# Same-block scores of two heads in one stationary operand, in blocks of 64 keys, with five score steps a unit

## Chip, cores and metric

The kernel runs on all 8 cores of one Trainium2 chip. Each core works by itself on half of the tokens of one batch (512 of 1024); no core waits for another. The metric is the device time of the slowest core in microseconds; three runs of the kernel before gave 146.84, 147.04 and 147.08, median 147.04.

## The reference, cut to what matters

A two-layer transformer on x of shape (4, 1024, 128). Layer 0 (linear attention and 8 experts) is not touched. Layer 1 normalises its input and adds sparse attention of 16 heads of 8 columns, and a Fourier product. A query sees the 256 strided keys (every fourth token) and the keys of its own block of 64 tokens, both causal:

```python
fmask = jnp.concatenate([mstr, mloc], axis=-1)
fk = jnp.concatenate([k_str (256 strided keys), fk_loc (the 64 keys of the block)], axis=-2)
w = softmax(einsum('bhnqd,bhnkd->bhnqk', fq, fk) * scale + fmask)
o1 = einsum('bhnqk,bhnkd->bhnqd', w, fv)
```

## The kernel before, in words

The 512 queries are 4 tiles of 128. The heads are 4 groups of 4, and a head group with a pair of tiles is a unit: 8 units, u = 0 to 7. The program of every engine walks one list of steps, made by `late_steps` (L105), and does its share of each step in that order; an engine's queue is in order, so a step that waits holds up all later steps of that engine. Steps carry a letter, a unit or head group, and an index:

- K: one piece of the queries or keys of a head group. PE makes it in three products, ACT reads it out twice (L425 to L430), POOL subtracts the two (L726). After the last key piece of a group SP copies the 26 rows of each of its 4 heads into that head's own column range of `kz` (L371), so that other heads' rows there are zero: four copies of 26 x 3072 B on one semaphore a group (`k_rows`).
- V: the value rows of some tiles. PE L1168, ACT L438.
- A: scores with queries on the partitions, two heads and one tile (three products of 256 columns, L1206 to L1208), and their row maxima on DVE (L976, two instructions a step). There are four A steps a unit; the two PSUM pairs alternate, so PE's step A(u,2) waits until DVE has read A(u,0) (L1191). A(1,0) is the first to read `kz` and waits for `k_rows` of group 0 (L1182), A(2,0) for that of group 1.
- N, M: the negative maxima (DVE L984, L986), and their transposition on PE (L1212), added to the queries by DVE (`qm`, L992). The scores of the unit need `qm`.
- S: scores with keys on the partitions, and their exponentials on ACT (L448). Six steps: two same-block ("local") steps of two heads each, two with the core's own strided keys, two with the other half's. A local step is four products of 128 keys by 128 queries, and one product of 512 columns that adds the mask; half of each 128 x 128 square lies between two different blocks and is masked out.
- P: probabilities times values, in three parts (local, own, other), into bank 7, four heads side by side in strips of 32 columns of the array (L1256 to L1261). The operands are plain fp32, for which the trace shows two records a product.
- O, then W or T: ACT copies the sums out (L454), PE transposes them (L1273), DVE divides (L1020, L1022).

During u the list interleaves A(u+1,2), A(u+1,3) of the next unit, the S steps of u, all P of u-1, N and M of u+1, and A(u+2,0), A(u+2,1). Ahead of u = 0 stand the pieces and maxima of unit 0 ("the lead"), with products that nothing reads: 4 ahead of the first maxima (`BUSY`, L1401) and 2 each ahead of A(0,2) and A(0,3) (`BESIDE`, L1193).

Of the kernel before, what the change touches and what calls it, by code (L numbers as in the profile page):

```python
# [36 lines left out]
BUSY, BESIDE = 4, (0, 0, 2, 2)  # L37
# [44 lines left out]
SETS = 2 * len(PARTS)  # L82
# [9 lines left out]
LEAD_MB = (6, 7, 6, 7, 4, 5, 6, 7, 4, 7, 4, 5, 6, 4, 6, 7, 7)  # L92
# [6 lines left out]
V_SLOTS = (((2, 5),), ((5, 6), (0, 2)))  # L99
# [5 lines left out]
def late_steps():  # L105
    steps = [("K", 0, 2), ("K", 1, 2), ("A", 0, 0), ("A", 0, 1), ("V", 0, 1), ("A", 0, 2), ("K", 0, 3), ("A", 0, 3),
             ("K", 1, 3), ("K", 2, 1), ("N", 0, 0), ("A", 1, 0), ("M", 0, 0), ("K", 2, 3), ("A", 1, 1), ("K", 2, 2)]
    ends = [("K", 3, 1), ("K", 3, 2), ("K", 3, 3), ("Y", 0, 1)]
    for u in range(UNITS - 1):
        more = u + 1 < UNITS  # L110
        steps += [("A", u + 1, 2)] * more
        steps += [("S", u, 0)]
        steps += [("A", u + 1, 3)] * more
# [7 lines left out]
        steps += [("S", u, 4)]  # L121
        if u + 2 < UNITS:
            steps += [("A", u + 2, 0), ("S", u, 5), ("A", u + 2, 1)]
        else:
            steps += [("S", u, 5)]
# [3 lines left out]
        [("O", u - 1, 0), ("S", u, 3), ("S", u, 4), ("S", u, 5), ("T", u - 1, 0), ("P", u, 0), ("P", u, 1), ("U", 0, 0),  # L129
# [3 lines left out]
STEPS = late_steps()  # L133
ALL_STEPS = EARLY_STEPS + GAP_STEPS + STEPS
# [11 lines left out]
def score_bank(n):  # L146

    k = n - UNITS * SETS + 2 * len(END_SB)
    if k < 0:
        return SB[n % len(SB)], n - len(SB)  # L150
    return END_SB[k % len(END_SB)], n - len(END_SB) if k >= len(END_SB) - len(SB) else None

# [28 lines left out]
def build(nc, a, out):  # L181
    with ExitStack() as ctx:
# [28 lines left out]
        xnT, z, zs = sb("xnT", [P, TOK]), sb("z", [P, TOK]), sb("zs", [P, TOK])  # L211
# [29 lines left out]
        mloc, mloc_r = sb("mloc", [P, P]), sb("mloc_r", [P, P], F32R)  # L241
        bvT, shift = sb("bvT", [P, P]), sb("shift", [P, D])
        rank, pick, twice = sb("rank", [P, P]), sb("pick", [P, P]), sb("twice", [P, 2])

        vall = sb("vaug", [P, (2 + NO) * NH * (HD + 1) + 32 - HD - 1])
        vaug = vall[:, 0:(2 + NO) * NH * (HD + 1)].rearrange("p (t h e) -> p t h e", t=2 + NO, h=NH)
# [6 lines left out]
        kz0 = sb("kz", [P, GH, KC], F32R)  # L253
        kz12 = W1s[:, 0:2 * KE, :].rearrange("p e n -> p (e n)").rearrange("p (k r c) -> p k r c", k=2, r=GH)
        kz = [kz0[:, :, :], kz12[:, 0, :, :], kz12[:, 1, :, :]]
# [78 lines left out]
        def values_of(tile, h):  # L334
            lo = (tile * NH + h) * (HD + 1)
            return vall[:, lo:lo + 32]
# [4 lines left out]
        def other_half(p):  # L341
            return pair(1 - p)
# [6 lines left out]
        def _(sp):  # L349
# [27 lines left out]
            sp.dma_start(kz[1].bitcast(F32), kz0[:, :, :].bitcast(F32)).then_inc(kz_copied, 16)  # L377
# [12 lines left out]
        def _(act):  # L390
# [22 lines left out]
            def layer1(wk, kind, g, i):  # L413
# [18 lines left out]
                elif kind == "V":  # L432
                    misc_full(act, wk)
                    at = 0
                    act.wait_ge(twice_ready, 2)
                    for lo, hi in V_SLOTS[i]:
                        n = (hi - lo) * D
                        last = S.activation(vaug[:, lo:hi, :, 0:HD], bank[wk.misc()][:, at:at + n]  # L438
                                            .rearrange("p (j h e) -> p j h e", h=NH, e=HD), ACT.Identity,
                                            scale=twice[:, 1:2] if lo else 1.0)  # L440
                        at += n
                    last.then_inc(m_used[wk.misc()], 1)
                elif kind == "S":
                    n = SETS * g + i
                    act.wait_ge(s_ps, n + 1)
                    if n >= 8:
                        act.wait_ge(p_used, (n - 8) // 2 + 1)
                    S.activation(pT[:, n % 8, :], bank[score_bank(n)[0]], ACT.Exp,  # L448
                                 bias=e_["otherm"] if PARTS[i // 2] == "other" else 0.0).then_inc(p_ready, 1)
                elif kind == "O":  # L450
# [3 lines left out]
                    S.activation(onum[:, g % 2, :], bank[OB][:, pair(g % PAIRS)], ACT.Copy).then_inc(on_ready, 1)  # L454
# [66 lines left out]
            for c in range(2):  # L521
                n = width[c]
                for e in range(E):
# [37 lines left out]
                    if c == 0 and e == E - 1:  # L561
# [3 lines left out]
                        S.activation(mloc_r[:, :], mloc[:, :], ACT.Copy).then_inc(identr_ready, 1)  # L565
# [5 lines left out]
                    if c == 1 and e == 1:  # L571
                        act.wait_ge(rank_ps, 1)
                        act.wait_ge(kz_clear, 1)
                        for r in range(GH):
                            S.activation(kz0[:, r, TOK:KC], bank[6][:, 0:P], ACT.Copy)
# [25 lines left out]
        def _(pool):  # L601
# [6 lines left out]
            G_.memset(kz0[:, :, :].bitcast(F32), 0.0).then_inc(kz_clear, 1)  # L608
# [38 lines left out]
            def masks_transposed():  # L647
# [13 lines left out]
                for lo, other in ((0, 64), (64, 0)):  # L661
                    last = G_.memset(mloc[lo:lo + 64, other:other + 64], FAR)
                link(last)
                pool.sem_inc(mask_ready, 1)

            def clear():
# [10 lines left out]
                link(G_.tensor_copy(vaug[:, 2:, :, HD], twice[:, 1:2].unsqueeze(2).broadcast_to([P, NO, NH])))  # L677
# [33 lines left out]
            def layer1(wk, kind, g, i):  # L711
                if kind == "K" and wk.piece() != DVE_PIECE:
# [4 lines left out]
                    if g >= 2 and side == "K":  # L717
                        pool.wait_ge(k_rows[g - 2], 16 * GH)
# [22 lines left out]
        def _(dve):  # L741
# [202 lines left out]
            def layer1(wk, kind, g, i):  # L944
# [51 lines left out]
                elif kind == "T" and g == UNITS - 1:  # L996
                    heads, p = g // PAIRS, g % PAIRS
                    misc_full(dve, wk)
                    sums = bank[wk.misc()][:, 0:PW].rearrange("p (t r e) -> p t r e", t=2, r=GH)
# [47 lines left out]
        def _(pe):  # L1047
# [101 lines left out]
            def layer1(wk, kind, g, i):  # L1149
# [26 lines left out]
                elif kind == "A":  # L1176
# [15 lines left out]
                    if n < len(BESIDE):  # L1192
                        busy(BESIDE[n], AB[n % 2][0])  # L1193
# [291 lines left out]
```

## Time and profile before

| | |
|---|---|
| runs (median, lowest, highest) | 147.04, 146.84, 147.08 us |
| the profiled execution | 146.87 us |
| its span on the slowest core (core 5) | 145.1 us |
| spans of the 8 cores | 143.6 to 145.1 us |
| PE busy | 133.8 us, 92% |
| DVE, ACT, POOL busy | 97.2, 85.0, 46.8 us |

A row of the timeline is: start, length, engine, line, operation, output<-inputs, shape, count of like instructions in a row, and in brackets idle time of that engine before it with what ended it. All matrix products have line L1049 (a helper), so they are told apart by their operands: `W1s,qs` or `kz,qs` are A steps, `qm,W1s` or `qm,kz` S steps, `mloc_r,identr` the mask, `identr,nm` the M step, `experts,vaug` the P steps. A product's record is longer than its share of PE; what it costs is the distance from its start to the next start. In the chain of waits a row is start, length, what the chain went through.

### The profile page before, as it was taken

To read this page: it belongs to the slowest core of one execution; us is meant where nothing else is said; L and a number is where in the kernel's file an instruction comes from. 1 tells how busy PE (TensorE), PEld (TensorE's weight loads), DVE (VectorE), ACT (ScalarE), POOL (GpSimd) and SP (SyncE) were. 2 spreads that over 40 slices of the span, in tenths; PEclk is the share of its full clock that TensorE was granted. 3 is DMA by queue.
4 is the path that set the end of the run, shared out by engine and by line. 5 is a ranking of instruction groups with operands and counts; after the bars stand their busy time and mean duration, and the time that the engine had idled before them with its cause. 6 is when DMAs were issued, how large, how long until landed. Compare 5 with 4: busy or idle time off the path is not lost.

```text
span 145.1 us, 3162 instructions; the slowest of 8 cores (143.6 to 145.1 us)
## 1 busy us (share of the span) xinstructions
PE 133.8 (92%) x1108; PEld 116.0 (80%) x1108; DVE 97.2 (67%) x343; ACT 85.0 (59%) x182; POOL 46.8 (32%) x79
## 2 busy tenths in 40 slices
PE   5987999999999999999999978999989898989982
PEld 4745998988999999999996667877787877768741
DVE  0577989896556677777554889768685969594032
ACT  4116787474526473236987766768676565647840
POOL 8451361683478902000545755041110110000000
PEclk9999999999999999999999999999999999999997
DMA  4799991000000000039590330300210000000002
GB/s 84 197 306 301 292 366 45 0 0 2 5 0 2 0 0 5 0 108 318 160 287 0 88 88 5 88 0 2 55 38 0 2 5 0 0 5 0 0 5 72
DMA packets 3683, 10.63 MB, mean 73 GB/s; under 512 B 682, under 2 KB 1460, under 8 KB 3284
## 3 DMA queue, kind: packets, MB, share of 16 engines
q1 hardware_dynamic: 3504, 10.41, 24.5%
q8 instruction: 9, 0.15, 0.4%
q10 hardware_dynamic: 164, 0.02, 0.1%
q14 instruction: 6, 0.05, 0.1%
HBM read 5.75 MB, written 0.26 MB: 41 GB/s over the span
## 4 chain that ended last, share of the span: by engine, by line
PE 61%; DVE 21%; DMA 4%; issue 4%; ACT 3%; POOL 3%; SPq 1%; DVEq 0%; ACTq 0%
PE banks L1049 59%; DVE junk L976 6%; DMA x_tok<-x_dram 4%; DVE actT L887 2%; POOL ln L612 1%; DVE stats L769 1%; DVE gt L816 1%; DVE zs L826 1%; DVE x_tok L872 1%; PE banks L1273 1%; POOL zl L639 1%; POOL qs L726 1%; DVE carry L834 1%; DVE moments L748 0%; DVE nm L986 0%
## 5 line engine op out<-in xcount | busy, mean ns | idle before, releaser
L976 DVE CUSTOM_DVE_ANT_0 junk<-banks,mask 128x384 f32<-128x384 f32 x64 | 31.7, 553 | 4.0 <-PE banks L1049 4.0
L531 ACT ACTIVATE sil<-banks,pack 128x384 f32<-128x384 f32 (+1 forms) x32 | 16.7, 527 | 21.6 <-PE banks L1049 21.5
L1049 PE MATMUL banks<-xh,W1s 128*128 128x384 f32 (+1 forms) x128 | 25.6, 321 | 0.3 <-DVE actT L887 0.2
L448 ACT ACTIVATE experts<-banks 128x512 f32<-128x512 f32 x32 | 18.3, 599 | 10.3 <-PE banks L1049 10.1
L887 DVE SCALAR_TENSOR_TENSOR actT<-banks,pack,sil 128x384 f32<-128x384 f32 (+1 forms) x32 | 17.3, 548 | 7.1 <-ACT sil L531 6.7
L1049 PEld LDWEIGHTS banks<-xh,W1s 128*128 128x128 f32 x128 | 19.5, 190 | 1.2 <-ACT xh L411 0.5
L1049 PE MATMUL banks<-experts,actT 128*128 128x128 f32 x160 | 20.4, 276 | 0.0
L1049 PEld LDWEIGHTS banks<-experts,actT 128*128 128x128 f32 x160 | 19.4, 191 | 0.2 <-issue 0.2
L1049 PE MATMUL banks<-xl,W1s 128*128 128x384 f32 (+1 forms) x64 | 14.7, 311 | 0.6 <-DVE xl L781 0.6
L872 DVE SCALAR_TENSOR_TENSOR x_tok<-banks,w,x_tok 128x128 f32<-128x128 f32 x40 | 11.8, 345 | 4.5 <-PE banks L1049 3.8
L616 POOL TENSOR_TENSOR W1s<-experts,W1s 128x512 fp32r<-128x512 f32 x7 | 9.1, 1305 | 13.9 <-ACT W1s L403 12.2
L1049 PE MATMUL banks<-experts,vaug 128*32 128x128 f32 (+1 forms) x256 | 12.3, 329 | 0.0
L1049 PE MATMUL banks<-qm,W1s 128*128 128x128 f32 (+1 forms) x64 | 11.9, 287 | 0.0
L1049 PEld LDWEIGHTS banks<-xl,W1s 128*128 128x128 f32 x64 | 10.7, 189 | 0.9 <-DVE xl L781 0.9
L1049 PEld LDWEIGHTS banks<-qm,W1s 128*128 128x128 f32 x64 | 9.1, 190 | 2.6 <-issue 1.6
L1049 PE MATMUL banks<-qm,kz 128*128 128x128 f32 (+1 forms) x64 | 10.8, 284 | 0.1
L448 ACT ACTIVATE experts<-banks,early 128x512 f32<-128x512 f32 x16 | 10.3, 689 | 0.6
L1049 PEld LDWEIGHTS banks<-qm,kz 128*128 128x128 f32 x64 | 9.0, 190 | 1.9 <-ACT experts L448 1.0
L1049 PE MATMUL banks<-W1s,qs 128*128 128x256 f32 x48 | 8.5, 286 | 1.0 <-DVE mx L976 1.0
L726 POOL TENSOR_TENSOR qs<-xst,hp 128x384 fp32r<-128x384 f32 (+1 forms) x5 | 3.9, 785 | 16.9 <-ACT hp L430 16.8
L1049 PEld LDWEIGHTS banks<-experts,vaug 128*32 128x32 f32 x256 | 6.7, 109 | 3.1 <-issue 1.5
L1049 PE MATMUL banks<-qm 128*128 128x512 f32 x19 | 7.3, 550 | 1.5 <-POOL qm L605 1.5
(222 smaller groups left out, 250.0 us busy)
## 6 DMA issues: line engine op xcount, KB each, us to landing
experts<-experts_dram SPq DMA_DIRECT2D x7, 384.0 KB, 12.2
W1s<-kz SPq DMA_DIRECT2D x1, 1536.0 KB, 7.0
W1s<-W1s SPq DMA_DIRECT2D x1, 1536.0 KB, 7.3
pack<-pack_dram SPq DMA_DIRECT2D x1, 1028.0 KB, 15.0
kz<-ks SPq DMA_DIRECT2D x8, 78.0 KB
W1s<-ks SPq DMA_DIRECT2D x8, 78.0 KB
pack<-pack_dram SPq DMA_DIRECT2D x1, 578.5 KB, 8.5
x_tok<-x_dram SPq DMA_DIRECT2D x1, 320.0 KB, 6.3
```

Of the source, the lines that this page charges most:

```text
L448: S.activation(pT[:, n % 8, :], bank[score_bank(n)[0]], ACT.Exp, bias=e_["otherm"] if PARTS[i // 2] == "other" else 0.0).then_inc(p_ready, 1)
L531: S.activation(sil[:, u % 2, 0:n], bank[2 * (u % 2)][:, 0:n], ACT.Silu, bias=b1[:, j, e:e + 1]).then_inc(sil_ready, 1)
L612: G_.tensor_tensor(ln[:, 2, t], ln[:, 1, t], power[:, t], ALU.pow).then_inc(root_ready, 1)
L616: G_.tensor_tensor(W1l[e], experts[:, e, 0:2 * HF], W1h[e].bitcast(F32), ALU.subtract).then_inc(w1l_ready, 1)
L639: G_.tensor_tensor(zl[:, cols[c]], z[:, cols[c]], zh[:, cols[c]].bitcast(F32), ALU.subtract).then_inc(zl_ready, 1)
L726: G_.tensor_tensor(dst, halves[0], halves[1].bitcast(F32), ALU.subtract).then_inc(qk_ready, 1)
L769: last = V.bn_stats(stats[:, t, :], x[:, t, :])
L816: link(V.tensor_tensor(hot, hot, e_["desc"].unsqueeze(1).broadcast_to(wide), ALU.mult))
L872: last = V.scalar_tensor_tensor(out=x[:, t, :], in0=bank[4 + e % 2][:, sub(c, t)], scalar=w9[:, t, e + 1:e + 2], in1=x[:, t, :], op0=ALU.m ...
L887: V.scalar_tensor_tensor(out=actT[:, e % 2, j, 0:n], in0=bank[2 * (u % 2) + 1][:, 0:n], scalar=b1[:, 2 + j, e:e + 1], in1=sil[:, u % 2, 0: ...
L976: V.tensor_tensor_reduce(junk[:, 2 * (n % 2) + m, :].rearrange("p (k n) -> p k n", k=3), mine, mask1[:, tile, :].rearrange("p (k n) -> p k ...
L1049: return pe.matmul(o, l, r_, start=first, stop=last, **k)
```

## The change

Same-block scores are taken in blocks of 64. `kz` gets another layout: for each block of 64 keys the keys of two heads stand side by side, so that one stationary operand of 128 columns holds two heads of one block; it meets the block's 64 queries, and 8 such products (4 blocks, two pairs of heads) with one mask product are the only local step. S has five steps a unit. P follows: a value operand of 32 columns holds two heads in 16 columns each; the sums of a unit are 128 x 128 instead of 128 x 256, so O, T and W handle half. The own and other parts use products of 128 columns, twice as many, with a zero half. The copies of key rows become eight a group: four of 26 x 1024 B, and four of 26 rows in 8 pieces of 256 B (208 pieces). POOL clears the larger value operands. V becomes three steps. The unread products beside A(0,2) and A(0,3) go, and K and V steps stand there. DVE takes M(0) ahead of A(1,0); PE does not.

```diff
-BUSY, BESIDE = 4, (0, 0, 2, 2)
+BUSY = 4
-SETS = 2 * len(PARTS)
+BL = 64
+NB = OWN // BL
+SETS = 2 * len(PARTS) - 1
-V_SLOTS = (((2, 5),), ((5, 6), (0, 2)))
+V_BLOCKS = ((slice(0, 4), slice(1, 5)), (slice(5, 7), slice(6, 8)), (slice(4, NB, 3), slice(0, 6, 5)))
+SW = 16
-    steps = [("K", 0, 2), ("K", 1, 2), ("A", 0, 0), ("A", 0, 1), ("V", 0, 1), ("A", 0, 2), ("K", 0, 3), ("A", 0, 3),
-             ("K", 1, 3), ("K", 2, 1), ("N", 0, 0), ("A", 1, 0), ("M", 0, 0), ("K", 2, 3), ("A", 1, 1), ("K", 2, 2)]
+    steps = [("K", 0, 2), ("K", 1, 2), ("A", 0, 0), ("A", 0, 1), ("V", 0, 1), ("A", 0, 2), ("K", 1, 3), ("A", 0, 3),
+             ("V", 0, 2), ("K", 0, 3), ("K", 2, 1), ("K", 2, 3), ("N", 0, 0), ("A", 1, 0), ("M", 0, 0), ("A", 1, 1)]
         steps += [("S", u, 0)]
+        steps += [("K", 2, 2)] * (u == 0)
         steps += [("A", u + 1, 3)] * more
...
         steps += [("W", u - 1, 0)] * (u > 0)
-        steps += [("S", u, 4)]
         if u + 2 < UNITS:
-            steps += [("A", u + 2, 0), ("S", u, 5), ("A", u + 2, 1)]
+            steps += [("A", u + 2, 0), ("S", u, 4), ("A", u + 2, 1)]
...
+def sums_first(steps):
+    at = steps.index(("A", 1, 0))
+    assert steps[at + 1] == ("M", 0, 0)
+    return steps[:at] + [steps[at + 1], steps[at]] + steps[at + 2:]
...
+        vstr = zz[:, 0:NH * 3 * SW].rearrange("p (a c) -> p a c", a=NH)
...
                     for r in range(GH):
                         rows = slice(32 * r, 32 * r + KM)
-                        sp.dma_start(kz[g % KZ][rows, r, :].bitcast(F32),
-                                     ks[rows, g % 2, :].bitcast(F32)).then_inc(k_rows[g], 16)
+                        sp.dma_start(k_rest[g % KZ][rows, r, :].bitcast(F32),
+                                     ks[rows, g % 2, OWN:KC].bitcast(F32)).then_inc(k_rows[g], 16)
+                        sp.dma_start(k_local[g % KZ][rows, r // 2, :, r % 2, :].bitcast(F32),
+                                     ks[rows, g % 2, 0:OWN].rearrange("p (b c) -> p b c", c=BL).bitcast(F32)
+                                     ).then_inc(k_rows[g], 16)
...
-                G_.memset(vall[:, (2 + NO) * NH * (HD + 1):], 0.0)
-                G_.memset(vaug[:, 0:2, :, HD:HD + 1], 1.0)
+                G_.memset(vloc[:, :, :, :], 0.0)
+                link(G_.memset(vstr[:, :, :], 0.0))
+                link(G_.memset(vstr_of[:, :, :, HD:HD + 1], 1.0))
...
-            wk.run(layer1, GAP_STEPS + STEPS)
+            wk.run(layer1, GAP_STEPS + sums_first(STEPS))
...
-                        for m, r in enumerate(two):
-                            for t in range(2):
-                                mm(o[:, tiles[2 * m + t]], k[:, r, tiles[2 * p + t]], q[:, tiles[t]], m + t == 0, False,
-                                   skip_group_check=True)
-                        last = mm(o.rearrange("p (t k) -> p t k", k=P), identr[:, :],
-                                  mloc_r[:, :].unsqueeze(1).broadcast_to([P, 4, P]), False, True,
+                        for h in range(2):
+                            for m in range(2 * PAIRS):
+                                n_at, b_at = (2 * PAIRS * h + m) * BL, (NB * h + 2 * PAIRS * p + m) * P
+                                mm(o[:, n_at:n_at + BL], k[:, b_at:b_at + P], q[:, m * BL:(m + 1) * BL],
+                                   h + m == 0, False, skip_group_check=True)
+                        last = mm(o.rearrange("p (t k) -> p t k", k=BL), identr[:, :],
+                                  mloc_r[:, :].unsqueeze(1).broadcast_to([P, 512 // BL, BL]), False, True,
...
-                    for t in range(2 if local else 1):
-                        for r in range(GH):
+                    for m in range(2):
+                        for strip in range(4):
...
-                    half = bank[OB][:, other_half(p)]
-                    for t in range(2):
-                        last = pe.transpose(half[:, tiles[t]], onum[:, g % 2, tiles[t]], ident)
-                    last.then_inc(w_ps, 1)
+                    pe.transpose(bank[OB][:, other_half(p)], onum[:, g % 2, 0:P], ident).then_inc(w_ps, 1)
```

## Rows read from the trace of the kernel before

**Rows 1.** The page of the slowest core: the granted clock in 40 slices, in tenths.

```profile
PEclk9999999999999999999999999999999999999997
```

**Rows 2.** The chain of waits, one unit: start, length, what it went through.

```profile
100.36 4.64 PE banks L1049 x54
...
106.13 0.56 DVE junk L976
```

**Rows 3.** The timeline of PE over the same unit, from gate to gate.

```profile
100.36 0.60 PE L1049 MATMUL banks<-W1s,qs 128*128 128x256 f32 x3 [0.28 <-DVE mx L976]
100.79 0.56 PE L1049 MATMUL banks<-qm,W1s 128*128 128x128 f32 x4
101.19 0.45 PE L1049 MATMUL banks<-mloc_r,identr 128*128 128x512 f32 x1
101.48 0.52 PE L1049 MATMUL banks<-W1s,qs 128*128 128x256 f32 x3
...
102.60 1.51 PE L1049 MATMUL banks<-experts,vaug 128*32 128x128 f32 x32
104.04 0.50 PE L1049 MATMUL banks<-qm,W1s 128*128 128x256 f32 x2
104.38 0.34 PE L1049 MATMUL banks<-identr,nm 128*128 128x128 f32 x2
...
105.57 0.52 PE L1049 MATMUL banks<-W1s,qs 128*128 128x256 f32 x3
...
107.31 0.36 PE L1049 MATMUL banks<-W1s,qs 128*128 128x256 f32 x1 [0.36 <-DVE mx L976]
```

**Rows 4.** The timeline of DVE in that unit, between N and the next maxima.

```profile
104.75 0.42 DVE L992 TENSOR_TENSOR qm<-banks,qs 128x256 fp32r<-128x256 f32 x1 [1.26 <-PE banks L1049]
...
105.56 0.23 DVE L1022 TENSOR_TENSOR experts<-banks,rd 128x64 f32<-128x64 f32 x1
```

**Rows 5.** The timeline of PE in layer 0: products of 64 columns, and the next one.

```profile
16.63 0.64 PE L1049 MATMUL banks<-pack 128*128 128x64 f32 x4
17.10 0.28 PE L1083 MATMUL banks<-early,pack 128*128 128x128 f32 x1
```

**Rows 6.** Busy time by window, P products alone: the local part, then own and other.

```profile
102.60:103.06 0.46, 0.46 (x16) 0.46 (x20) 0.00 (x0) 0.00 (x0) 1.00 0.00 0
103.06:104.04 0.98, 0.98 (x24) 0.39 (x16) 0.00 (x0) 0.00 (x0) 1.00 0.33 82
```

**Rows 7.** The timeline of SP: copies of key rows (groups 0 and 2), the last row from its third.

```profile
78.96 3.33 SPq L371 DMA_DIRECT2D kz<-ks  x4
...
89.90 3.10 SPq L371 DMA_DIRECT2D W1s<-ks  x4
...
91.48 1.53 SPq L371 DMA_DIRECT2D W1s<-ks  x2
```

**Rows 8.** Busy time by window behind those of group 2; the last columns are DMA's.

```profile
94.20:94.40 0.20, 0.20 (x3) 0.20 (x3) 0.20 (x1) 0.20 (x2) 0.00 (x0) 1.00 0.01 0
```

**Rows 9.** The timeline of PE: A(1,0) in the lead, M(1), and the gate of u = 1.

```profile
84.59 0.52 PE L1049 MATMUL banks<-kz,qs 128*128 128x256 f32 x3
...
90.86 0.41 PE L1049 MATMUL banks<-identr,nm 128*128 128x128 f32 x2 [0.73 <-DVE nm L986]
...
93.47 0.40 PE L1049 MATMUL banks<-W1s,qs 128*128 128x256 f32 x2
```

**Rows 10.** The chain of waits: the last gate, that of u = 6.

```profile
128.16 4.63 PE banks L1049 x54
```

**Rows 11.** The timeline of PE at the end: S(7,2), and the last P part.

```profile
134.68 0.40 PE L1049 MATMUL banks<-qm,kz 128*128 128x256 f32 x2
...
138.95 0.64 PE L1049 MATMUL banks<-experts,vaug 128*32 128x256 f32 x8
```

**Rows 12.** The timeline of POOL in layer 0: a clear, and an idle stretch behind it.

```profile
43.69 1.39 POOL L681 MEMSET mask<- 128x1536 f32 x1 [0.15 <-POOL vaug L677]
...
56.30 0.87 POOL L612 TENSOR_TENSOR ln<-ln,power 128x3 f32<-128x3 f32 x1 [5.19 <-DVE ln L750]
```

More of the change, by code:

```diff
@@ L332, in converted, with sums_at @@
             return qk_ready, piece + (piece < DVE_PIECE)
[L334 to L336 removed]
+        def sums_at(p):
+            return slice(p * PW, p * PW + P)
         def pair(p):
@@ L341, in other_half @@
         def other_half(p):
-            return pair(1 - p)
+            return sums_at(1 - p)
         def misc_full(eng, wk):
@@ L433, in layer1 @@
                     misc_full(act, wk)
[L434 to L441, printed above, removed]
+                    act.wait_ge(mask_ready, 2)
+                    n = 4 * D if i == 0 else 2 * D
+                    for m, blocks in enumerate(V_BLOCKS[i]):
+                        rows = slice(BL * m, BL * m + BL)
+                        last = S.activation(vloc[rows, blocks, :, SW * m:SW * m + HD], bank[wk.misc()][rows, 0:n]
+                                            .rearrange("p (b a m e) -> p b a m e", a=NH // 2, m=2, e=HD)[:, :, :, m, :],
+                                            ACT.Identity, scale=twice[rows, 1:2])
+                    if i == 1:
+                        last = S.activation(vstr_of[:, :, :, 0:HD], bank[wk.misc()][:, n:n + 2 * D]
+                                            .rearrange("p (a m e) -> p a m e", m=2, e=HD), ACT.Copy)
                     last.then_inc(m_used[wk.misc()], 1)
@@ L453, in layer1 @@
                         act.wait_ge(*normalised[g - 2])
-                    S.activation(onum[:, g % 2, :], bank[OB][:, pair(g % PAIRS)], ACT.Copy).then_inc(on_ready, 1)
+                    S.activation(onum[:, g % 2, 0:P], bank[OB][:, sums_at(g % PAIRS)], ACT.Copy).then_inc(on_ready, 1)
                 elif kind == "T":
@@ L1168, in layer1 @@
                 elif kind == "V":
-                    pe.wait_ge(xn2T_ready, i + 1)
-                    rows = [xn2T[:, s] for s in tiles]
-                    rows = rows[0:3] if i == 0 else [rows[3], xn2T[:, ST - 1:OWN:ST], xn2T[:, OWN:TOK]]
-                    for k, row in enumerate(rows):
-                        last = mm(o[:, tiles[k]], row, w1["wv"])
+                    pe.wait_ge(xn2T_ready, 2 if i else 1)
+                    blocks = [range(NB)[b] for b in V_BLOCKS[i]]
+                    for k, (lo, hi) in enumerate(zip(*blocks)):
+                        if hi == lo + 1:
+                            last = mm(o[:, tiles[k]], xn2T[:, lo * BL:lo * BL + P], w1["wv"])
+                        else:
+                            for m, b in enumerate((lo, hi)):
+                                last = mm(o[m * BL:m * BL + BL, tiles[k]], xn2T[:, b * BL:b * BL + BL], w1["wv"])
+                    if i == 1:
+                        for k, row in enumerate((xn2T[:, ST - 1:OWN:ST], xn2T[:, OWN:TOK])):
+                            last = mm(o[:, tiles[2 + k]], row, w1["wv"])
                     last.then_inc(m_ps, 1)
@@ L1215, in layer1 @@
                     n = SETS * g + i
-                    part, two = PARTS[i // 2], (2 * (i % 2), 2 * (i % 2) + 1)
+                    part, two = PARTS[(i + 1) // 2], (2 * ((i + 1) % 2), 2 * ((i + 1) % 2) + 1)
                     if i == 0:
@@ L1251, in layer1 @@
                     local = PARTS[i] == "local"
-                    for t in range(2 if local else 1):
-                        for r in range(GH):
-                            rows, h, at = slice(32 * r, 32 * r + 32), GH * heads + r, (r % 2) * PW
-                            probs = pT[:, (2 * n + r // 2) % 8, :]
+                    for m in range(2):
+                        for strip in range(4):
+                            t, h = divmod(strip, 2)
+                            rows, at = slice(32 * strip, 32 * strip + 32), heads * GH // 2 + h
                             if local:
-                                last = mm(bank[OB][rows, tiles[2 * p + t]], values_of(2 + 2 * p + t, h),
-                                          probs[:, at + t * P:at + (t + 1) * P], t == 0, False, skip_group_check=True)
-                            else:
-                                last = mm(bank[OB][rows, pair(p)], values_of(("own", "other").index(PARTS[i]), h),
-                                          probs[:, at:at + PW], False, PARTS[i] == "other", skip_group_check=True)
+                                probs, b = pT[:, SETS * g % 8, :], 2 * t + m
+                                n_at = (2 * PAIRS * h + b) * BL
+                                last = mm(bank[OB][rows, p * PW + m * BL:p * PW + (m + 1) * BL],
+                                          vloc[:, 2 * PAIRS * p + b, at, :], probs[:, n_at:n_at + BL],
+                                          m == 0, False, skip_group_check=True)
+                            else:
+                                probs, n_at = pT[:, (SETS * g + 2 * i - 1 + h) % 8, :], m * PW + t * P
+                                last = mm(bank[OB][rows, sums_at(p)], vstr[:, (i - 1) * NH // 2 + at, SW * m:SW * m + 2 * SW],
+                                          probs[:, n_at:n_at + P], False, PARTS[i] == "other", skip_group_check=True)
                     last.then_inc(p_used, 1)
```

79 lines of the change are left out of this document (41 added, 38 removed).

## The prediction

> **What bounds the kernel now.** I read the page first: PE is busy 92% of the span (the table), and its granted clock is at the upper level (2.4 GHz) in every slice but at the ends [rows 1]. A busy PE need not be the limit, so the chain of waits is next. In a unit it runs 4.64 us over PE, then over the transpositions, S and A products, then over DVE's maxima, and so round again [rows 2]. The timeline of PE shows the ring: PE opens a unit with A(u+1,2), but that step waits for the PSUM pair that DVE reads in A(u+1,0). I call its start the gate. Gates lie 107.31 - 100.36 = 6.95 us apart [rows 3]; from the gate of u = 1 at 93.47 to that of u = 6 at 128.16 there are five periods of 6.94 [rows 9, 10]. A period has three pieces:
> - gate to M on PE: 104.38 - 100.36 = 4.02 [rows 3];
> - M to the start of DVE's A(u+2,0): 106.13 - 104.38 = 1.75, set by PE, which brings that step at 105.57; DVE was through with the division at 105.56 + 0.23 = 105.79 and waited 0.34 [rows 2 to 4];
> - that start to the next gate: 107.31 - 106.13 = 1.18, two maxima and the hand-over.
> S(u,5), A(u+2,1) and K lie beside the third piece. So what counts is what leaves the first two pieces, what the change does to the lead ahead of the first gate, and what it does behind the last gate.
>
> **The five periods.** *Local scores.* Before: two steps of 0.69 (100.79 to 101.48 [rows 3]): four products in 0.40 and the mask in 0.29. After: one step of eight products and one mask. Halving the columns buys nothing in the eight. Four products of only 64 columns with a stationary of 128 started 0.47 us from first to successor, 0.12 each [rows 5], and the four of 128 columns 0.40, 0.10 each [rows 3]: the load of 128 columns sets the pace. So 8 x 0.105 + 0.29 = 1.13. One local step less takes 1.38 - 1.13 = 0.25 out, the first "own" step (two products of 0.12) takes the freed place ahead of P, 0.24, and the third S step behind P now stands behind A(u+2,0), so it leaves the second piece.
> *P.* Before: 16 records in 0.46 and 16 in 0.98, of which 8 x 0.109 = 0.87 streams twice 128 columns four strips at a time and 0.11 is the change-over behind it [rows 6]. After, own and other are eight strip groups of 128 columns: 0.87 + 0.11 again. The local part is four groups of 64 columns; no row shows one. It costs at least half of a 128-column group, 0.055, if streaming sets it, and at most a whole one, 0.11. The loads of 32 columns leave PEld idle for more than half of the second window [rows 6], so streaming is nearer, and I take 0.065: 0.26. P is 1.24, range 1.20 to 1.42, before 1.44.
> *First piece after:* A 0.44, local 1.13, A 0.35, own step 0.24, change-over into P 0.08 (102.60 less 101.48 + 0.35 + 0.69 [rows 3]), P 1.24, S 0.34: 3.82, before 4.02. The second maxima step is ready 0.45 later than now, because the local step ahead of it is longer; DVE then has N ready 3.72 after the gate, just ahead of PE's 3.82, so this hides, with 0.1 to spare.
> *Second piece after:* PE needs 0.6 from M to A(u+2,0) and 0.56 to hand it over, 1.16. DVE, though, needs 105.79 - 104.38 = 1.41 for M, the division and what lies between [rows 3, 4]. It becomes the limit: 1.41 at most, and I take 1.40, against 1.75. The one transposition that W loses lies beside this and gives nothing.
> A period is then 3.82 + 1.40 + 1.18 = 6.40, a gain of 0.54 (0.35 to 0.6 by the bounds). Five: **-2.7** (-1.8 to -3.0). ACT does five exponentials for six and is not late.
>
> **The end.** Behind the last gate the same first piece holds, and S(7,0) needs the queries of M(7), 104.75 + 0.42 - 104.38 = 0.79 behind M [rows 3, 4] and 0.1 of hand-over: 4.72 instead of 133.30 - 128.16 = 5.14 (133.30 is 134.68 less two local steps of 0.69 [rows 10, 11]). From there to the last P part, 138.95 - 133.30 = 5.65 [rows 11], the change takes one local step (0.25), 0.20 and 0.20 in two local P parts, one transposition (0.11): 4.88. What follows is unchanged. **-1.2** (-0.8 to -1.4).
>
> **The lead.** Moves that cost nothing beside what follows: the clears of 2,816 more values a partition are about 2.6 us at the rate of a clear (1.39 for 1,536), covered by 5.19 us in which POOL waits behind them [rows 12]; uncovered they would delay layer 1 by their own length. The third V step and V's extra read-outs on ACT lie in the wait for key rows that follows; without it they are 0.7 on PE. V(0,0) has a fourth product, two records of 0.11, on a full PE: +0.2 to everything until the first maxima. The unread products and the gaps beside A(0,2), A(0,3) give DVE's first maxima back about 0.9, but that now ends in another wait.
> *The copies of key rows.* SP issues them one by one: four took 3.33 (the first is dearer), four later ones 3.10, the third of which began 1.58 behind the first: starts 0.79 apart [rows 7]. The time does not come from bytes but from the issue, so eight need twice that. What waits behind: PE's A(1,0) and all that follows it; SP's copies of group 1; and POOL's subtraction for group 2 (L718), which nothing needs before u = 2. The eighth of group 0 starts at 78.96 + 3.37 + 3 x 0.79 = 84.7, with the 0.2 at 84.9. The last of the later four started at 91.48 + 0.79 = 92.27, and DMA's share is nil from 94.2 [rows 7, 8], so I add 2.2 for flight and signal: all rows are there at 87.1. A(1,0), which waits for them, ran at 84.59 [rows 9], so it is 2.5 late; and M(0) stands *behind* it on PE, with the first scores behind that. DVE does M(0) first (free at 88.5), then A(1,0), so the gate of u = 0 opens at 88.5 + 1.18 = 89.7. From there: A 0.44, local 1.13, K(2,2) 0.35, then A(1,3), 91.7; its maxima end at 93.2, N(1) 0.5, hand-over 0.14: M(1) at 93.8 instead of 90.86 [rows 9]. Then S and the A(2,0) behind it, at 94.3; group 1's copies, issued behind the first eight, land at 85.8 + 7 x 0.79 + 0.2 + 2.2 = 93.7, in time by 0.6. DVE starts that step at 94.9, and the gate of u = 1 opens at 94.9 + 1.18 = 96.1 instead of 93.47: **+2.6**.
> The price of a copy in 208 pieces is in no row; the nearest are these of 26 pieces (0.79 a start), and I take that. Bounds: nothing for the four strided ones, so that the rows land when they do now and A(1,0) follows the pieces at 85.1; the same count from there gives +0.6. Twice 0.79 gives +8, since SP then feeds group 1 too late as well.
> Against cutting a copy in two speaks a rule of the Trainium skill (DMA: Bandwidth & Descriptors, Anatomy of one DMA and Rules for kernel authors): small transfers should be coalesced, since each has a fixed cost of about 2.0 us. Were that paid one after another, group 1 would land near 111 and the estimate would be 162; in [rows 7, 8] starts are 0.79 apart and the last lands 2.2 behind its issue, so the fixed part overlaps, and the sum goes by the rows.
>
> **Sum.** -2.7 - 1.2 + 2.6 = -1.3. The profiled execution took 146.87, 0.17 under the median of the runs: 145.6, or against the median 147.04 - 1.3 = **145.7**. A measurement can tell about 0.2% (0.3 us) from no change.
>
> **Rivals.**
> 1. *The copies don't press* (0.16). If a strided copy issues in half the time or less, the lead loses 0.6 to 1.2: 143.7 to 144.3. For: nothing else in the lead is late. Against: plain copies of the same 26 rows start 0.79 apart [rows 7], and I see no reason for a strided one to be cheaper.
> 2. *The other side: a strided copy issues slowly* (0.16). Eight of sixteen copies ahead of A(2,0) are strided. Up to about 0.86 each, group 1 still lands by 94.3; beyond it every 0.1 costs 0.8. At 1.03 the gate of u = 1 opens at 97.4 and the whole gain is gone; at 1.1 the time is 147.5, at 1.5 it is 150.8. For: 208 pieces for 26. Against: the starts of the later four are even to 0.01, so a fixed course of SP looks likelier than one that counts pieces.
> The Trainium skill (DMA: Bandwidth & Descriptors, Anatomy of one DMA) says, of another issuing path than SP's, that many descriptors can be emitted before their incremental cost shows; by that this rival fails, and no row here shows it.
> 3. *The clock* (0.06). By the working above PE gets gaps of 2.0, 1.6 and 1.3 us in the lead, where the longest that the rows show is 0.73 [rows 9]. If the clock falls to 1.2 GHz there, the 3 us of products on the path behind A(1,0) take twice as long: about 148. Against: it never fell in the kernel before [rows 1].
> 4. *The periods hardly shrink* (0.07), since DVE or N takes over sooner: 0.25 each, 147.1.
>
> **Numbers.** The forecast (0.55) itself spans 144.6 to 146.9. Of 0.55, 0.50 is faster, 0.03 the same, 0.02 slower; rival 1 is faster (0.16), rivals 2 and 3 slower (0.19 of 0.22, the rest the same), rival 4 splits. Faster 0.68, same 0.08, slower 0.24. The range takes in rival 1 to 143.9 and the cheaper part of rivals 2 and 3 to 148.1.
>
> **What would show it.** Right: starts of SP's copies about 0.79 apart and 16 of them in a row from 79; PE idle before A(1,0) until about 87; the gate of u = 1 near 96; periods near 6.4 with DVE without a gap between the division and A(u+2,0); a local step of 1.1; the last P part 9.6 behind the last gate. Wrong: A(1,0) at 85 (rival 1), strided copies above 1 us (rival 2), a clock below full in the lead (rival 3), periods above 6.7 (rival 4).

## The result: slower, and where the profile after puts it

The kernel after takes 150.14 us (150.01 to 150.48, four runs) against 146.94 (146.76 to 147.08) beside it: ratio 1.0222, 95% interval 1.0199 to 1.0245. Forecast was 145.7, faster. Of the experiments below, four (marked "second batch") ran on a chip on which cores 4 to 7 were slower in every kernel, the kernel before too (148.57 us there); of these four I use the spans of cores 0 to 3, which were 143.7 to 145.1 for the kernel before in the same batch.

The page of the slowest core (core 1): the span and the granted clock in 40 slices:

```profile
span 148.2 us, 3410 instructions; the slowest of 8 cores (147.8 to 148.2 us)
...
PEclk9999999999999999999999975559999999999999
```

Against [rows 1] the clock is not at its upper level (2.4 GHz) throughout: in three slices it stands at half (1.2 GHz), and a fourth holds the fall. Busy time by window shows where; the column behind POOL is the granted clock:

```profile
core 1: us, PE busy (x) PEld busy (x) DVE busy (x) ACT busy (x) POOL busy (x), PEclk, DMA share, GB/s
70.00:84.50 14.50, 14.08 (x114) 12.30 (x112) 9.02 (x36) 13.28 (x31) 9.12 (x12) 1.00 0.42 123
84.50:87.60 3.10, 0.05 (x2) 0.01 (x1) 0.00 (x0) 1.81 (x5) 0.46 (x1) 0.90 0.19 47
87.60:90.76 3.16, 2.07 (x9) 1.80 (x9) 1.62 (x6) 0.00 (x0) 1.91 (x3) 0.50 0.19 47
90.76:96.93 6.17, 5.25 (x22) 4.88 (x23) 3.38 (x14) 2.61 (x5) 0.99 (x2) 0.50 0.12 29
96.93:100.59 3.66, 3.66 (x15) 3.66 (x16) 2.19 (x8) 1.37 (x2) 0.00 (x0) 0.50 0.12 32
100.60:106.80 6.20, 5.80 (x84) 5.22 (x83) 4.65 (x20) 4.83 (x9) 1.52 (x2) 1.00 0.14 34
```

Until 84.5 PE is full and the clock is up. From there to 87.6 PE does nothing, the clock falls toward the end of that wait, and then all 13 us to the gate of u = 1 run at half clock. The timeline of SP shows what PE waited for, the timeline of PE what followed:

```profile
78.96 0.93 SPq L393 DMA_DIRECT2D kz<-ks  x1
...
83.50 0.85 SPq L395 DMA_DIRECT2D kz<-ks  x1
84.39 0.78 SPq L393 DMA_DIRECT2D kz<-ks  x1
85.21 0.86 SPq L395 DMA_DIRECT2D kz<-ks  x1
```

```profile
87.59 1.01 PE L1078 MATMUL banks<-kz,qs 128*128 128x256 f32 x3 [3.05 <-DMA kz<-ks]
...
90.76 0.98 PE L1078 MATMUL banks<-kz,qs 128*128 128x256 f32 x3 [1.09 <-DVE mx L1005]
91.54 1.75 PE L1078 MATMUL banks<-qm,kz 128*128 128x64 f32 x8
...
96.93 0.66 PE L1078 MATMUL banks<-identr,nm 128*128 128x128 f32 x2 [0.93 <-DVE nm L1015]
...
100.59 0.54 PE L1078 MATMUL banks<-W1s,qs 128*128 128x256 f32 x3
100.97 0.98 PE L1078 MATMUL banks<-qm,kz 128*128 128x64 f32 x8
```

The eighth copy begins at 85.21, the rows are there for A(1,0) at 87.59, 3.0 later than in [rows 9]. The same local step takes 2.13 (91.54 to the next product at 93.67) and then 1.13 (100.97 to 102.10): one is at half clock, the other not. The gate of u = 1 opens at 100.59 instead of 93.47 (both executions begin to copy at 78.96 [rows 7], so their times compare).

Steady state is another matter. The timeline of PE over a unit, gate to M, and the chain of waits from that gate to the last one:

```profile
106.85 0.59 PE L1078 MATMUL banks<-W1s,qs 128*128 128x256 f32 x3 [0.45 <-DVE mx L1005]
...
109.08 0.43 PE L1078 MATMUL banks<-experts,vloc 128*32 128x64 f32 x16
109.33 1.06 PE L1078 MATMUL banks<-experts,zz 128*32 128x128 f32 x32
110.32 0.51 PE L1078 MATMUL banks<-qm,W1s 128*128 128x256 f32 x2
110.66 0.34 PE L1078 MATMUL banks<-identr,nm 128*128 128x128 f32 x2
```

```profile
106.85 4.16 PE banks L1078 x69
111.03 0.44 DVE qm L1021
...
111.85 0.22 DVE experts L1051
112.07 0.46 DVE junk L1005
...
132.47 4.45 PE banks L1078 x71
```

Gate to M is 3.81, P is 1.24 (0.25 for its local part), and DVE goes from the division (111.85) into the next maxima (112.07) without a pause. Five periods take 132.47 - 100.59 = 31.88 instead of 34.69 [rows 9, 10]. So, against the kernel before: **lead +7.12, periods -2.81, end (148.2 - 132.47 = 15.73, before 145.1 - 128.16 = 16.94 [rows 10]) -1.21; together +3.1**, which is 148.2 - 145.1.

### The profile page after: what moved, and what is told of

It is laid out like the page before. It is cut to its first block, busy times and chain, and to the rows that moved or that the text cites. A ratio compares the mean times of both kernels' runs of the same rounds, so it can differ in the third digit from the quotient of the medians.

```text
span 148.2 us, 3410 instructions; the slowest of 8 cores (147.8 to 148.2 us)
## 1 busy us (share of the span) xinstructions
PE 132.0 (89%) x1228; PEld 120.1 (81%) x1228; DVE 97.0 (65%) x343; ACT 81.9 (55%) x179; POOL 49.3 (33%) x79
## 4 chain that ended last, share of the span: by engine, by line
PE 55%; DVE 19%; ACT 7%; DMA 6%; issue 5%; SPq 5%; POOL 1%; DVEq 0%
PE banks L1078 54%; DVE junk L1005 5%; DMA x_tok<-x_dram 4%; SPq L393 2%; DVE actT L916 2%; SPq L395 2%; DVE qm L1021 2%; DMA kz<-ks 2%; ACT W1s L455 1%; DVE gt L845 1%; DVE zz L855 1%; ACT L613 1%; POOL ln L640 1%; DVE experts L1051 1%; DVE rd L1049 1%
## 5 line engine op out<-in xcount | busy, mean ns | idle before, releaser
L475 ACT ACTIVATE experts<-banks 128x512 f32<-128x512 f32 x24 | 13.9, 598 | 18.8 <-PE banks L1078 17.9
L1078 PE MATMUL banks<-kz,qs 128*128 128x256 f32 x36 | 8.2, 345 | 5.7 <-DMA kz<-ks 3.1
L1078 PE MATMUL banks<-qm,kz 128*128 128x64 f32 (+1 forms) x64 | 11.9, 316 | 0.0
L475 ACT ACTIVATE experts<-banks,early 128x512 f32<-128x512 f32 x16 | 10.8, 685 | 2.1 <-PE banks L1078 1.8
L1078 PEld LDWEIGHTS banks<-kz,qs 128*128 128x128 f32 x36 | 6.5, 234 | 6.6 <-issue 3.3
L1078 PE MATMUL banks<-W1s,qs 128*128 128x256 f32 x48 | 9.4, 308 | 1.9 <-DVE mx L1005 1.9
L1078 PE MATMUL banks<-qm,W1s 128*128 128x64 f32 (+1 forms) x64 | 11.0, 285 | 0.0
L1078 PEld LDWEIGHTS banks<-qm,kz 128*128 128x128 f32 x64 | 10.4, 225 | 0.7 <-issue 0.4
L1078 PEld LDWEIGHTS banks<-W1s,qs 128*128 128x128 f32 x48 | 8.0, 210 | 2.5 <-issue 2.3
L1021 DVE TENSOR_TENSOR qm<-banks,qs 128x256 fp32r<-128x256 f32 x8 | 3.4, 425 | 9.3 <-PE banks L1078 9.3
```

The lines of the kernel that those rows point to most:

```text
L1021: V.tensor_tensor(qm[:, g % 2, :], bank[wk.misc()][:, 0:PW], qs[:, g // PAIRS, pair(g % PAIRS)].bitcast(F32), ALU.add).then_inc(qm_ready, 1)
L1078: return pe.matmul(o, l, r_, start=first, stop=last, **k)
```

## The experiments

*Theory*, formed on this profile: eight copies issued one by one make A(1,0) late, PE stands idle, the clock falls, and the lead runs at half clock. *Rivals*: late rows alone cost it, the clock being a by-product; the missing unread products, not the wait, let the clock fall; the new layout itself is slow.

### The clock held by unread products

The first run fills the wait ahead of A(1,0), the other two also the gaps ahead of A(1,2) and M(1):

```diff
+                        if n == 2 * PAIRS:
+                            pe.wait_ge(a_used, 2 * (n - 1))
+                            busy(12, AB[n % 2][0])
                         pe.wait_ge(k_rows[heads], 2 * 16 * GH)
```

> The kernel after, with 12 unread products of 512 columns (the ones of BUSY) put on PE ahead of A(1,0), behind K(2,3), where PE stood idle 3.05 us; copies and everything else unchanged, so the key rows still land near 87.5. Theory (the fall of the granted clock is the larger part of the loss): A(1,0) starts at 87.6 as before, the clock stays at 2.4 GHz past it, the gate of u = 1 opens near 96.3 instead of 100.6, the time is 145.5 to 146.5. If later gaps near 1.3 us let the clock fall all the same, part of it comes back: 147 to 149. Rival (the late key rows alone cost it, the clock is a by-product): gate of u = 1 at 100.6, time 150 within 0.5.

149.64 us, ratio 1.016 (1.0097 to 1.0223): by the medians about a quarter of the loss is gone, but the interval reaches up to the kernel after's 1.0222. The 145.5 to 146.5 that I had put first is missed. The execution shown is the fastest of the six (148.09); the timeline of PE and a window of its slowest core:

```profile
84.35 2.98 PE L1078 MATMUL banks<-wreph,identr 128*128 128x512 f32 x12
87.56 0.62 PE L1078 MATMUL banks<-kz,qs 128*128 128x256 f32 x3 [0.23 <-DMA kz<-ks]
...
90.19 0.59 PE L1078 MATMUL banks<-kz,qs 128*128 128x256 f32 x3 [1.43 <-DVE mx L1005]
...
98.47 0.72 PE L1078 MATMUL banks<-W1s,qs 128*128 128x256 f32 x3
```

```profile
92.10:98.80 6.70, 5.68 (x26) 5.41 (x25) 4.14 (x15) 3.82 (x8) 0.99 (x2) 0.50 0.15 37
```

A(1,0) is as late as before, yet the clock passes it at full and falls only behind the next gap, of 1.43, on all eight cores. I had given that the smaller part. The time alone would fit the rival (150 within 0.5); the gate, at 98.47 instead of 100.59, does not.

> The kernel after with unread products of 512 columns in all three gaps of PE's lead: 12 ahead of A(1,0) as in the first run, 5 ahead of A(1,2) (gap of 1.43 there in that run), 5 ahead of M(1) (gap of 1.0 at half clock, about 1.5 at full). Key rows as late as before. Theory: the clock is full on all 8 cores, what is left is the lateness of the rows alone; A(1,0) at 87.6, gate of u = 1 at 96.3 to 96.6 on the base of the kernel after, spans 144.0 to 144.4, time 145.8 to 146.2. If the filled products run over into the path, each gap adds up to 0.3. Rival (late rows alone carry the loss): 149 or more.

Second batch (148.71 us): in the profiled execution cores 0 to 3 have 144.3 to 145.0 and full clock all through the lead; level with the kernel before. M(1) came late because its unread products stood behind a wait for ACT, so the run was made again with them ahead of it (`busy(3, OB)` behind S(0,1)):

> The kernel after with the clock held: 12 unread products ahead of A(1,0), 5 ahead of A(1,2), and 3 behind S(0,1) (in the earlier run the last ones stood behind a wait for ACT, ran over and held M(1) back). Theory: full clock through the lead; the late rows alone leave it about level with the kernel before, since the lead costs 3.5 to 3.9 where periods and end give back 4.0: 146.2 to 146.8. Rival (late rows alone carry the loss of 3.2): 149 or more.

146.95 us, ratio 1.0009 (0.9994 to 1.0025). The chain of waits of its slowest core, a window, and POOL's timeline beside N(1):

```profile
84.43 1.46 SPq L393
...
88.32 0.80 PE banks L1078 x5
...
90.95 2.44 PE banks L1078 x18
...
94.49 0.74 DVE nm L1013
...
95.58 2.16 PE banks L1078 x15
...
97.85 4.15 PE banks L1078 x69
...
129.79 4.44 PE banks L1078 x71
```

```profile
88.30:97.80 9.50, 8.12 (x53) 6.91 (x53) 6.90 (x25) 3.78 (x8) 2.93 (x5) 1.00 0.16 39
```

```profile
94.46 0.73 POOL L755 TENSOR_TENSOR ks<-xst,hp 128x256 fp32r<-128x256 f32 x1
```

Twenty products that nothing reads take 150.14 to 146.95, though a gap of 1.03 ahead of M(1) (95.58) is left: the clock is worth the whole loss of 3.2 us. The late rows alone eat what the rest gains: lead 97.85 - 93.47 = +4.38, periods (129.79 - 97.85 = 31.94) -2.75, end (145.5 - 129.79 = 15.71) -1.23, sum +0.4. "Late rows alone carry it" falls; 146.2 to 146.8 was a little low: N's first operation took 0.72 to 0.74 instead of 0.18 on all eight cores, and on four of them one copy was held up (1.02 to 1.46). The execution shown took 147.31, the second longest of ten.

### Eight copies in the kernel before

```diff
-                        sp.dma_start(kz[g % KZ][rows, r, :].bitcast(F32),
-                                     ks[rows, g % 2, :].bitcast(F32)).then_inc(k_rows[g], 16)
+                        for cut in (slice(0, KC // 2), slice(KC // 2, KC)):
+                            sp.dma_start(kz[g % KZ][rows, r, cut].bitcast(F32),
+                                         ks[rows, g % 2, cut].bitcast(F32)).then_inc(k_rows[g], 16)
...
```

> The kernel before with each copy of key rows cut into two plain halves of 384 columns, so that a group is eight copies; nothing else. Theory: issues of about 0.78 each until 85.2, rows of group 0 at 87.3, PE idle 2.7 us ahead of A(1,0), the clock falls to 1.2 GHz there as in the kernel after, gate of u = 1 at 100 or later instead of 93.5, 152 to 154. Rival (late rows alone, no fall of the clock): gate of u = 1 at 96 to 96.5, 149.4. Rival (the clock falls only because the unread products beside A(0,2) and A(0,3) are gone): no fall here, 149.4.

150.95 us, ratio 1.0276 (1.0257 to 1.0295). A window and the timeline of PE on the slowest core:

```profile
87.20:97.40 10.20, 9.89 (x43) 9.19 (x42) 6.67 (x25) 5.09 (x10) 1.77 (x4) 0.50 0.20 53
```

```profile
85.92 0.63 PE L1050 MATMUL banks<-kz,qs 128*128 128x256 f32 x3 [2.03 <-DMA kz<-ks]
...
97.17 0.65 PE L1050 MATMUL banks<-W1s,qs 128*128 128x256 f32 x3
```

The copies alone, with every unread product in place and nothing of the new layout, bring the fall, on all eight cores. It is milder than I wrote: PE idles 2.03, not 2.7, and half clock lasts from some 3 us on core 0 to some 10 on core 2, shown here. So my 152 to 154 is missed, and the 149.4 of both rivals too. (The copies of this core begin at 78.09 instead of 78.96 [rows 7], so counted from there its gate is 4.6 late, not 3.7.)

> The kernel before with eight plain copies a group, and 7 unread products ahead of A(1,0), where PE was idle 2.03 us. Theory: full clock, lateness of the rows alone: A(1,0) and all gates later by 1.5 to 2.5 than in the kernel before, 148.3 to 149.4, against 150.95 without the fill. Rival (clock incidental): 150.9.

Second batch (150.56 us): in the profiled execution cores 0 to 3 at 145.6 to 146.6 with full clock, against 147.5 to 148.9 for the same cores in that of the run without the fill: 2 us for the clock, and some 1.5 to 2 for late rows.

### Which part lets the clock fall

First the kernel before without its unread products beside the maxima (`BESIDE = (0, 0, 0, 0)`):

> The kernel before without the unread products ahead of A(0,2) and A(0,3), nothing else. Theory (only the long wait for key rows lets the clock fall): PE gets gaps under 1 us there, the clock stays at 2.4 GHz; A(1,0) waits for the rows that land when they did, 84.6; 146.4 to 147.2. Rival (the unread products are what keeps the clock up): it falls to 1.2 GHz in the lead, 149 or more.

147.61 us, ratio 1.0066 (1.0025 to 1.0107). Core 6, the slowest of the profiled execution (145.2, clock 0.974), with a window and a row of PE's timeline at its start, which is A(1,0) behind the longest gap since 78:

```profile
83.00:89.70 6.70, 6.64 (x29) 6.25 (x29) 4.24 (x16) 3.19 (x7) 3.43 (x6) 0.50 0.21 50
```

```profile
83.00 1.01 PE L1049 MATMUL banks<-kz,qs 128*128 128x256 f32 x3 [0.27 <-DMA kz<-ks]
```

I was wrong here: the clock fell on two of eight cores (0 and 6; core 0 has 143.2 and 0.988), on core 6 with no gap over 0.27 in the 5 us ahead. In the ten executions of this run between one and seven cores show a mean clock under 0.99, and the times go from 146.78 to 149.09. In the profiled one the medians of the two dies are 143.3 and 143.5, against 144.4 and 144.9 in the kernel before, and only the slowest core is not faster. So those products cost time and guard the clock, and the rival needed a run in the kernel after, with the four put back:

```diff
+                    if n in (2, 3):
+                        busy(2, AB[n % 2][0])
```

> The kernel after with the two unread products each ahead of A(0,2) and A(0,3) put back, nothing else. Theory (the wait for key rows lets the clock fall): PE still idle about 3 us or a little less ahead of A(1,0), half clock behind it, 149.5 to 150.5. Rival (the missing products let it fall): clock full past A(1,0), 146.5 to 147.5.

150.21 us, ratio 1.0217 (1.0173 to 1.0261); A(1,0) starts behind 1.92 us of idle PE on the slowest core, instead of 3.05, and the clock falls there on all eight cores all the same. So the wait is enough by itself, in this kernel as in the one before. That the missing products can let the clock fall too, on some cores and without a long wait, the run before shows; here they are not needed for it.

### Two semaphores a group

A(1,0) waits for heads 0 and 1, A(1,1) for heads 2 and 3:

```diff
-                    elif n == 2 * PAIRS or n % (4 * PAIRS) == 0:
-                        pe.wait_ge(k_rows[heads], 2 * 16 * GH)
+                    elif n in (4, 5) or n % (4 * PAIRS) in (0, 1):
+                        pe.wait_ge(k_rows[heads][i % 2], 16 * GH)
...
```

> The kernel after with two semaphores a group, so that A(1,0) waits only for the four copies of heads 0 and 1 (landing near 84.1) and A(1,1) for the four of heads 2 and 3 (87.5). No unread products. A(1,0) at 84.7, but PE then stands idle ahead of A(1,1) for over 2 us. Theory (idle PE in the lead lets the clock fall, whichever step waits): half clock from near 87 again, 149 to 150. Rival (what matters is when A(1,0) starts): 2 to 3 less than the kernel after, 147 to 148.

This failed as a test: the condition also catches A(0,1), which reads no copied rows and now waited for them. 159.15 us, ratio 1.084: PE idle 7.91 us in the middle of unit 0, clock 0.913 over the span. The condition mended (`n in (4, 5) or g and ...`):

> The kernel after with two semaphores a group: A(1,0) waits for the copies of heads 0 and 1, A(1,1) for those of heads 2 and 3; A steps of unit 0 wait for none. A(1,0) near 84.7, A(1,1) near 87.6 behind an idle PE. DVE has read A(1,0) by then, so A(1,2) follows at once, near 88.0 instead of 90.8. Theory (late rows and the clock both cost): the clock still falls behind the wait ahead of A(1,1), at least on some cores; 147.5 to 148.8. If the clock held: 144.5 to 145.5. Rival (the start of A(1,0) does not matter): 150.

147.37 us, ratio 1.0052 (1.0017 to 1.0086), just under the theory's 147.5. A(1,0) at 84.52, A(1,1) behind 2.46 us of idle PE with A(1,2) right behind it; the clock still falls on all cores (0.965 to 0.988). That is 2.8 us less than the kernel after for an edit of waits: DVE's first reading now lies inside the wait, and on the slowest core half clock stands for some 10 us instead of 13. No run takes the two apart.

### One copy a head

The strided keys stand in blocks of 64 with two heads side by side as well (their scores and values follow, in as many products), so 12 pieces of 256 B a row are one regular pattern:

```diff
-                        sp.dma_start(k_rest[g % KZ][rows, r, :].bitcast(F32),
-                                     ks[rows, g % 2, OWN:KC].bitcast(F32)).then_inc(k_rows[g], 16)
-                        sp.dma_start(k_local[g % KZ][rows, r // 2, :, r % 2, :].bitcast(F32),
-                                     ks[rows, g % 2, 0:OWN].rearrange("p (b c) -> p b c", c=BL).bitcast(F32)
-                                     ).then_inc(k_rows[g], 16)
+                        sp.dma_start(k_all[g % KZ][rows, r // 2, :, r % 2, :].bitcast(F32),
+                                     ks[rows, g % 2, :].rearrange("p (b c) -> p b c", c=BL).bitcast(F32)
+                                     ).then_inc(k_rows[g], 16)
...
```

> The kernel after with another layout of the key rows: the strided keys too stand in blocks of 64 with two heads side by side, so that one copy a head does (26 rows of 12 pieces of 256 B) and a group is four copies instead of eight; the own and other score steps take two heads of one block in a stationary of 128 columns, as many products as now; their value operand is cut in blocks in the same manner, for which V(0,2) gets two more column blocks. Theory (eight serial issues make the rows late, the wait lets the clock fall): copies of about 0.85 to 0.9 each issue until 82.5, the rows land near 84.9, A(1,0) starts near 85.1, the clock stays full, the gate of u = 1 opens near 94, periods 6.3 to 6.4 as in the kernel after; 143.0 to 144.0, faster than both. Rival (the new products or their layout are what is slow): 149 or more. Rival (a copy's issue grows with its pieces): copies of 1.0 or more, rows at 85.5 or later, 145 or more.

147.33 us, ratio 1.0022 (1.0006 to 1.0037): the 143.0 to 144.0 is missed, since I took the clock to stay full. No wait for rows is left, but a gap of 1.43 ahead of A(1,2) is, and at full clock one of 1.71 ahead of M(1). Windows on two cores of the one execution, of spans 141.9 and 145.5:

```profile
core 5: us, PE busy (x) PEld busy (x) DVE busy (x) ACT busy (x) POOL busy (x), PEclk, DMA share, GB/s
...
87.50:98.00 10.50, 8.68 (x105) 7.79 (x105) 8.26 (x33) 6.21 (x12) 3.06 (x6) 1.00 0.14 33
...
core 6: us, PE busy (x) PEld busy (x) DVE busy (x) ACT busy (x) POOL busy (x), PEclk, DMA share, GB/s
...
87.50:98.00 10.50, 9.22 (x40) 8.89 (x41) 6.22 (x25) 4.29 (x8) 2.10 (x4) 0.53 0.13 31
```

Same program, same gap, 3.6 us apart: core 5 does 105 products in the window, core 6 does 40. The layout is not slow (141.9 at full clock); the slowest core sets the time.

> The kernel with one copy a head, with 5 unread products ahead of A(1,2) and 6 ahead of M(1) (gaps of 1.43 and 1.71 in the core of it whose clock stayed full, which had a span of 141.9). Theory: full clock on all cores, all spans 141.8 to 142.3, time 143.6 to 144.1. Rival (the clock falls by chance or by other activity in these stages, not for the idle PE): spans up to 145.5 remain, 147.

> As the run before, and K(2,2) stands behind A(1,3) instead of ahead of it in the list of steps, with 4 unread products ahead of M(1). DVE waited for A(1,3) there. Expected: A(1,3) and M(1) 0.35 earlier, time 143.2 to 143.8. Rival (DVE had other work, or K(2,2) is late for its readers): no gain, 143.6 to 144.1.

Second batch (147.25 and 147.10 us): in the profiled executions cores 0 to 3 at 142.6 to 143.0, and 142.4 to 143.2, full clock on each; above what I wrote, and moving K(2,2) gained nothing clear. In both the fill ahead of A(1,2) had to wait for ACT to empty bank 7, and M(1) for ACT to empty its bank. Both mended, with M(1)'s fill left out and K(2,2) given bank 7 (against the first run with one copy a head):

```diff
-LEAD_MB = (6, 7, 6, 7, 4, 5, 6, 7, 4, 7, 4, 6, 7, 5, 4, 7, 6)
+LEAD_MB = (6, 7, 6, 7, 4, 5, 6, 7, 4, 7, 4, 6, 7, 5, 4, 7, 6, 7)
...
-        steps += [("K", 2, 2)] * (u == 0)
         steps += [("A", u + 1, 3)] * more
+        steps += [("K", 2, 2)] * (u == 0)
...
+                    if n == 2 * PAIRS + 2:
+                        pe.wait_ge(m_used[SB[1]], FILLS_OF[SB[1]])
+                        busy(5, SB[1])
```

> One copy a head; K(2,2) behind A(1,3) and into bank 7 instead of the bank that M(1) needs, so that M(1) does not wait for ACT; 5 unread products ahead of A(1,2), into bank 5, which is free earlier than bank 7. Expected by the theory: A(1,2) at 87.3, M(1) near 91.0, gate of u = 1 near 93.3 on the base of the core with 141.9; full clock, spans 141.2 to 141.8, 143.0 to 143.6. Rival (gaps of under 1 us ahead of M(1) still let the clock fall on some cores): 144.5 to 146.

**143.53 us, ratio 0.9782 (0.9764 to 0.98)**: faster than both kernels. Timeline of PE on the slowest core:

```profile
86.86 1.32 PE L1080 MATMUL banks<-wreph,identr 128*128 128x512 f32 x5
88.45 0.59 PE L1080 MATMUL banks<-kz,qs 128*128 128x256 f32 x3 [0.27 <-DVE mx L1007]
...
92.17 0.41 PE L1080 MATMUL banks<-identr,nm 128*128 128x128 f32 x2 [0.81 <-DVE nm L1017]
...
94.48 0.59 PE L1080 MATMUL banks<-W1s,qs 128*128 128x256 f32 x3
```

The gate of u = 1 at 94.48 is 1.0 behind the kernel before, and periods and end give back 3.9.

> As the run before without its 5 unread products: PE idle 1.43 us ahead of A(1,2), everything else the same. Theory: on some cores the clock falls to 1.2 GHz behind that gap, the slowest core sets the time: 145.5 to 147. Rival (the order of steps was what let it fall, not that gap): as the run before, 143.0 to 143.6.

145.52 us, ratio 0.9922 (0.9897 to 0.9948). Cores 0 and 4, and core 0's window behind the gap:

```profile
core 0: 143.7 us, clock 0.971
...
core 4: 140.9 us, clock 0.999
```

```profile
87.50:94.20 6.70, 6.39 (x27) 6.03 (x28) 3.83 (x16) 2.50 (x5) 1.90 (x4) 0.50 0.01 2
```

At the gap of 1.43 the clock fell on six of the eight cores of the profiled execution; cores 1 and 4 kept it. Five products that nothing reads are worth 2.0 us.

## Why the prediction was wrong, by its own steps

- **Periods, right.** 6.38 on average for 6.40; in the unit shown first piece 3.81 (3.82), P 1.24 (1.24), local step 1.13 (1.13), second piece 1.41 (112.07 - 110.66; 1.40), DVE the limit there. -2.8 for -2.7. Rival 4 is not the case.
- **End, right.** -1.21 for -1.2.
- **Copies, right in kind, small in size.** The starts are 0.82 apart behind a plain copy and 0.89 behind a strided one (83.50 to 84.39 to 85.21), not 0.79; A(1,0) at 87.59, not 87.1. Held at full clock the lead costs +4.4 in the execution shown, not +2.6: A(1,0) stands at 88.32 instead of 87.1 there (+1.2, half of it one copy held up), and N's first operation adds 0.56. What follows A(1,0) was counted right but for that.
- **V's +0.2, wrong.** V(0,0) takes 0.90 instead of 0.67, as priced, but PE waits for ACT behind it (until 76.84, and until 76.83 in the kernel before), so the copies begin at 78.96 as before.
- **Rival 2 (strided copies), not the case.** 0.85 for 208 pieces. The Trainium skill (DMA: Bandwidth & Descriptors, Anatomy of one DMA) says, of another path, that many descriptors go out before their cost shows. By that pieces should be nearly free, and SP agrees: four copies of 312 pieces take 3.71 with one copy a head, four of 26 pieces 3.33 [rows 7].
- **Rival 3 (the clock), the step that failed.** The sum took the lead at full clock, +2.6, and put the fall of the clock at nothing; the rival had the right mechanism and 0.06. I took "it never fell in the kernel before" [rows 1] as evidence against, though the longest gap there was 0.73 [rows 9], the change made gaps of 2.0, 1.6 and 1.3 by my own working, and it took away unread products that stood in just this stage. And I priced it at 3 us of products, which gives 145.7 + 3 = 148.7 and not the 148 that I wrote. But half clock lasted from before 87.6 to 100.6, through unit 0 whole: A(1,0) to gate 3.17 (2.6 forecast), gate to M(1) 6.17 (4.1), M(1) to the next gate 3.66 (2.3): +4.0. With 0.5 of lateness that makes the +7.1 of the lead out of +2.6. With the clock held the same three stretches took 2.63, 4.63 and 2.27 (88.32 to 90.95, 95.58 and 97.85; 0.56 of the second is N's slow operation): 3.5 less, and the medians of the two runs differ by 3.2.

## What to carry to other kernels

When a change makes PE wait where it never waited, price the clock first: such a wait can cost its length and then several us of work behind it at half speed (13 here), and one core of eight on which that happens sets the time. A few products that nothing reads, placed where their bank is already free and no wait stands ahead of them, can buy more than the whole rearrangement (2.0 us here for five, against 1.3 for one copy a head without them). And count issues, not bytes: the same key rows in one regular pattern of more, smaller pieces halve the number of copies at nearly the same price each.

## What the runs showed of the hardware that I had not expected

- The clock is not the same on all cores of an execution: with one copy a head and no unread products, cores of one run had 1.00 and 0.53 in the same window, behind the same gap of 1.43 us, and the core at 1.00 kept it through a gap of 1.71 as well. A gap of 1.43, or none over 0.27 with unit 0's products of 32 rows ahead of it, was enough on some cores; gaps ahead of M(1) of 0.81, and of 1.03 in the run with twenty unread products, let it stand on all eight where full products had filled the gap ahead of them. What decides it on a core is not shown by any run here.
- Half clock outlasts its cause: behind 3 us of idle PE it stood for 13 us in which PE was busy 11 of 13. With the four products put back it stood for some 6 us on some cores and some 13 on others of one execution.
- DVE's 128x8 operation on nm took 0.74 instead of 0.18 where POOL subtracted beside it: POOL from 94.46 to 95.19, DVE from 94.49 to 95.23. In the kernel after DVE began it midway through the same subtraction, at 96.27, took 0.31, and again ended with POOL (96.58 and 96.55); with K(2,2) moved (143.53 us) POOL was idle there, and it took 0.17. I read it as POOL's operation holding DVE's up; no run moves POOL's alone.
